# New orders of work on four engines in the last stage of a four-stage token kernel

### What is the reference?

```python
h = h + _L1_ffn_ref(_layernorm(h), ...)

def _L1_ffn_ref(x, sW1, sb1, sW2, sb2, sW3, sb3, eW1, eb1, eW2, eb2, eW3, eb3, gW, gb):
    # _shared_mlp: relu(x W1 + b1), relu(. W2 + b2), . W3 + b3   (64 -> 64 -> 128 -> 64)
    # _experts_mlp: the same for each of 4 experts               (64 -> 128 -> 64 -> 64)
    all_out = _experts_mlp(x, eW1, eb1, eW2, eb2, eW3, eb3)
    shared = _shared_mlp(x, sW1, sb1, sW2, sb2, sW3, sb3)
    gates = jax.nn.softmax(x @ gW + gb, axis=-1)
    topv, topi = jax.lax.top_k(gates, TOPK)            # 2 of 4
    topw = jax.nn.softmax(topv, axis=-1)
    sel = jnp.take_along_axis(all_out, topi[:, :, None, :], axis=-1)
    return shared + jnp.sum(sel * topw[:, :, None, :], axis=-1)
```

### Which lines change?

No operation is added or dropped. On TensorE the third layer is in two parts: `third_shared` (shared expert and biases) at the end of the step before, `third_weighed` (the two weighed products) in the old step. The second layer of the shared expert moves to the beginning of the next step, and the first layers 0 and 1 of group i+1 are issued at the end of step i. Each of the other engines has a new order too. `exists`, `wait` and the functions that are called are the same as before. At the beginning of the stage VectorE's step -1 is replaced by `choose` 0 and 1 of group 0, and two waits on the stage before (`s_raw`, `s_v`) stand earlier.

```diff
-        def third(g, p):
+        def third_shared(g, p):
...
-            pe.wait_ge(s_z, 2 * g + 2)
             pe.wait_ge(s_a2, 3 * g + 3)
+            pe.wait_ge(gate.s_wt, g + 1)
...
+        def third_weighed(g, p):
+            if not exists(g):
+                return
+            pe.wait_ge(s_z, 2 * g + 2)
             for j in range(2):
...
```

TensorE's step:

```diff
         def steps(i, p):
             q = 1 - p
-            first(i, p, 0)
-            first(i, p, 1)
-            third(i - 2, p)
+            second(i - 1, q, 2)
             first(i, p, 2)
-            second(i, p, 0)
-            first(i, p, 3)
+            third_weighed(i - 2, p)
             if exists(i - 1):
 
                 wait(pe, n.added, i - 2)
                 gate.turn(pe, i - 1, bank[TB_])
+            first(i, p, 3)
             if exists(i + 1):
 
                 wait(pe, gate.s_dve, gate.OPS * i + 1)
                 n.turn_by_halves(pe, i + 1, q, bank[XB])
+            second(i, p, 0)
+            spread(i - 1, q, 0)
             first(i, p, 4)
-            spread(i - 1, q, 0)
+            turn_outputs(i - 2, p)
             second(i, p, 1)
-            spread(i - 1, q, 1)
-            turn_outputs(i - 2, p)
-            second(i, p, 2)
             if exists(i + 1):
                 pe.wait_ge(s_xt, i + 2)
                 gate.multiply(pe, i + 1, xt[:, q, :], bank[XB])
+            first(i + 1, q, 0)
+            spread(i - 1, q, 1)
+            first(i + 1, q, 1)
+            third_shared(i - 1, q)
...
```

ScalarE's step:

```diff
         def steps(i, p):
             q = 1 - p
-            first(i, p, 0)
             if exists(i):
                 gate.exponentiate(act, i)
+            first(i, p, 2)
+            if exists(i - 1):
+
+                wait(act, s_y, i - 2)
+                gate.place(act, i - 1, q, k.columns(TB_))
             if exists(i - 2):
...
-            first(i, p, 2)
-            second(i, p, 0)
-            if exists(i - 1):
-
-                wait(act, s_y, i - 2)
-                gate.place(act, i - 1, q, k.columns(TB_))
             if exists(i + 1):
...
             first(i, p, 4)
+            second(i, p, 0)
             second(i, p, 1)
-            second(i, p, 2)
             if exists(i):
                 gate.tanh(act, i)
+            first(i + 1, q, 0)
             n.high_by_scalar(act, i + 2, p)
+            second(i, p, 2)
...
```

GpSimd's step:

```diff
         def steps(i, p):
+            n.low(pool, i + 1, 1 - p)
             n.root(pool, i + 2, p)
             if exists(i):
                 gate.weigh(pool, i)
-            n.low(pool, i + 2, p)
...
```

VectorE's step:

```diff
         def steps(i, p):
             q = 1 - p
-            choose(i, 0)
+            weigh(i - 2, p, 1)
+            n.scale(dve, i + 1, q)
+            choose(i, 2)
             first(i, p, 1)
-            choose(i, 1)
-            n.stats(dve, i + 2, p, (0, 1))
-            choose(i, 2)
-            n.stats(dve, i + 2, p, (2,))
-            choose(i, 3)
-            n.stats(dve, i + 2, p, (3,))
-            choose(i, 4)
+            n.stats(dve, i + 2, p)
             n.aggregate(dve, i + 2, p, (0,))
-            choose(i, 5, 6)
+            choose(i, 3, 4)
             first(i, p, 3)
-            choose(i, 7, 8)
             n.aggregate(dve, i + 2, p, (1,))
-            choose(i, 9)
+            choose(i, 5)
+            n.aggregate(dve, i + 2, p, (2,))
+            choose(i, 6, 7, 8, 9)
             weigh(i - 1, q, 0)
-            choose(i, 10, 11)
-            n.aggregate(dve, i + 2, p, (2,))
-            n.centre(dve, i + 2, p)
-            choose(i, 12)
-            weigh(i - 1, q, 1)
-            choose(i, 13)
+            choose(i, 10, 11, 12)
             if exists(i - 2):
...
+            choose(i, 13)
+            n.centre(dve, i + 2, p)
             choose(i, 14)
-            n.scale(dve, i + 2, p)
-
-        return steps
+            choose(i + 1, 0, 1)
+
+        return steps, choose
```

More of the change, by code:

```diff
@@ L1818, in left_first_to_tensor, with left_to_tensor @@
         pe.wait_ge(s_xt, NG)
-    def left_to_tensor(pe):
         pe.wait_ge(s_raw, NG)
         pe.wait_ge(s_v, NG)
+    def left_to_tensor(pe):
         pe.wait_ge(s_er, NG)
@@ L1914, in spread @@
             last.then_inc(s_wb, 1)
-        def third(g, p):
+        def third_shared(g, p):
+            if not exists(g):
+                return
+            pe.wait_ge(s_a2, 3 * g + 3)
+            pe.wait_ge(gate.s_wt, g + 1)
+            wait(pe, s_yt, g)
+            for s in range(2):
+                cols = slice(s * (N // 2), (s + 1) * (N // 2))
+                nc.tensor.matmul(bank[YB][s * D:(s + 1) * D, 0:N // 2], w3[:, 0, :], h2[:, p, 0, cols], start=True, stop=False)
+            for s in range(2):
+                cols = slice(s * (N // 2), (s + 1) * (N // 2))
+                for m, w in enumerate((k.hi["fb3"], k.lo["fb3"])):
+                    nc.tensor.matmul(bank[YB][s * D:(s + 1) * D, 0:N // 2], w[:, :], gate.wt[:, p, cols], start=False,
+                                     stop=False)
+        def third_weighed(g, p):
             if not exists(g):
@@ L1919, in third @@
             pe.wait_ge(s_z, 2 * g + 2)
[L1920 to L1931, removed]
             for j in range(2):
@@ L2294, in _ @@
         def _(dve):
-            (head, a, second_half, a_normalise, a_add), (e, e_choose, e_moments), (t, moments, clip), m = (
+            (head, a, second_half, a_normalise, a_add), (e, e_choose, e_moments), (t, moments, clip), (m, m_choose) = (
                 stage.vector(dve) for stage in stages)
@@ L2326, in _ @@
             t(NG - 2, 0)
-            m(-1, 1)
             t(NG - 1, 1)
+            m_choose(0, 0, 1)
             m(0, 0)
```

### Where does the old version spend its time?

The page is one execution under the profiler, slowest core; times in us unless marked ns, Lnnn a source line. Parts: engine busy times, 40 slices in busy tenths (PEclk is TensorE's granted clock), DMA queues, the critical chain, the costliest instruction groups (busy, mean ns, idle before and its releaser), DMA issues.

```text
span 993.2 us, 39206 instructions
## 1 busy us (share of the span) xinstructions
PE 927.4 (93%) x12132; PEld 721.1 (73%) x12132; DVE 828.5 (83%) x3296; ACT 769.7 (77%) x1939; POOL 501.4 (50%) x1009
## 2 busy tenths in 40 slices
PE   3498999999989999999999999989999899999996
PEld 1255666666658999999999998868888566666664
DVE  0686799999987888888888788879999888888884
ACT  1475899999977878788878878778998677777774
POOL 1664688878853232323233333337888444455441
PEclk9699999999989999999999999999999999999999
DMA  5800000000002223222232223210000000000000
GB/s 207 265 26 7 4 2 0 0 0 0 1 2 65 65 63 88 67 62 63 79 76 62 63 66 89 67 33 1 0 0 2 5 16 15 15 15 15 14 15 20
DMA packets 17988, 41.15 MB, mean 41 GB/s; under 512 B 5190, under 2 KB 8806, under 8 KB 17126
## 3 DMA queue, kind: packets, MB, share of 16 engines
q1 hardware_dynamic: 17344, 40.17, 13.8%
q10 hardware_dynamic: 576, 0.13, 0.1%
HBM read 36.34 MB, written 3.43 MB: 40 GB/s over the span
## 4 chain that ended last, share of the span: by engine, by line
PE 55%; issue 5%; DVE 5%; ACT 4%; POOL 1%; DVEq 1%; ACTq 0%; POOLq 0%
PE bank L1368 16%; PE bank L1388 16%; PE bank L1902 5%; PE bank L1881 3%; PE bank L1912 2%; PE bank L1631 2%; PE bank L1656 2%; PE bank L1152 2%; ACT m_wt L1301 2%; PE bank L1947 1%; PE bank L1403 1%; ACT m_h L1987 1%; PE bank L1668 1%; ACT m_h L1996 1%; DVE stats L232 1%
## 5 line engine op out<-in xcount | busy, mean ns | idle before, releaser
L1451 ACT ACTIVATE e_hidden<-bank,consts 128x372 f32<-128x372 f32 x512 | 264.4, 567 | 69.3 <-PE bank L1368 66.2
L1388 PE MATMUL bank<-e_hidden,consts 128*64 128x186 f32 x2048 | 210.4, 321 | 0.0
L1368 PE MATMUL bank<-x_columns,w_hi 128*64 128x372 f16 x1024 | 170.6, 322 | 0.0
L1368 PE MATMUL bank<-x_columns,w_lo 128*64 128x372 f16 x1024 | 170.1, 322 | 0.0
L358 POOL TENSOR_TENSOR norm_parts<-normed,norm_parts 93x256 f16<-93x256 f32 x128 | 86.0, 672 | 157.4 <-DVE norm_parts L340 115.1
L1388 PEld LDWEIGHTS bank<-e_hidden,consts 128*64 128x64 f32 x2048 | 156.1, 136 | 6.6 <-DVE e_sum L1501 0.3
L270 POOL TENSOR_TENSOR var_eps<-variances,eps 93x4 f32<-93x4 f32 x96 | 38.2, 398 | 202.0 <-DVE variances L258 183.6
L1501 DVE SCALAR_TENSOR_TENSOR e_weighed<-bank,consts,e_weights 128x186 f32<-128x186 f32 x192 | 70.0, 406 | 42.1 <-PE bank L1388 38.4
L274 POOL TENSOR_TENSOR rstd<-var_eps,neghalf 93x4 f32<-93x4 f32 x96 | 98.8, 1029 | 7.5
L232 DVE BATCH_NORM_STATS2 stats<-residual 93x6 f32 (+1 forms) x512 | 83.9, 208 | 19.8 <-DMA residual<-tokens 19.1
L941 POOL TENSOR_TENSOR a_kmask<-a_k,consts 128x752 f32<-128x752 f32 x64 | 91.5, 1451 | 10.7 <-issue 7.8
(11 more groups left out here) (227 smaller groups left out, 2570.7 us busy)
## 6 DMA issues: line engine op xcount, KB each, us to landing
e_weights<-weights_by_expert SPq DMA_DIRECT2D x128, 186.0 KB, 3.6
pixels<-in_x SPq DMA_DIRECT2D x4, 1536.0 KB, 8.6
out<-residual SPq DMA_DIRECT2D x32, 93.0 KB
residual<-in_txt SPq DMA_DIRECT2D x2, 1232.0 KB
consts<-in_f SPq DMA_DIRECT2D x1, 2418.5 KB, 23.7
weights_by_expert<-e_wt SPq DMA_DIRECT2D x64, 5.8 KB
consts<-in_f SPq DMA_DIRECT2D x1, 500.5 KB, 3.8
residual<-tokens SPq DMA_DIRECT2D x12, 32.0 KB, 2.1
```

The source lines that it names most:

```text
L1368: last = nc.tensor.matmul(bank[HB[c % AHEAD]][s * D:(s + 1) * D, 0:N], w[:, c * 128 + s * D:c * 128 + (s + 1) * D], xt[:, p, 0:N], start=m ...
L1388: last = nc.tensor.matmul(of_pair(YB[j % 2])[s * D:(s + 1) * D, e, :], w2[:, c, :], hid[:, c % RING, s * HALF:(s + 1) * HALF], start=c % 2 ...
L1451: nc.scalar.activation(hid[:, c % RING, :], bank[HB[c % AHEAD]][:, 0:N], ACT.Gelu, bias=b1[:, c:c + 1], scale=1.0 / WS0).then_inc(s_g, 1)
```

### What were the times without the change?

| | before |
|---|---|
| median of three runs | 994.1 us |
| profiled execution | 995.0 us, span 993.2 us |
| mean granted TensorE clock | 0.977 of full |
| busy in the span: PE, VectorE, ScalarE, GpSimd | 93%, 83%, 77%, 50% |
| last stage (about 782 to 993 us) in 850 to 870 us: PE, VectorE, ScalarE, GpSimd | 19.46, 17.63, 14.94, 9.96 us of 20 |

### What did the forecast say?

TensorE was taken to bound the last stage, with VectorE next: 0.39 us saved in each of about 30 groups is 11.7 us, plus under 0.5 us in the tail; 994.1 minus 12 gives 982 us, range 977 to 988.

### Faster or slower?

Faster: a run takes 1.6% less time than it did.

| | before | after |
|---|---|---|
| median | 994.76 us (4 runs) | 978.56 us (976.46 to 983.09, 4 runs) |
| ratio | | 0.9843, 95% interval [0.9813, 0.9873] |
| profiled execution, span | 995.0, 993.2 us | 976.46, 974.6 us |
| mean granted TensorE clock | 0.977 | 0.980 |

The change makes the kernel faster by 1.6% (1.3 to 1.9%), about 16 us.

A forecast was written before the change was run, and what follows sets the result against it.

The forecast's parts named there:

- both of its gaps: TensorE's waits in a group: 0.3 us before the first spread (ScalarE's copy), 0.17 us before the second (VectorE's weighing).
- That TensorE sets the pace and loses about 0.5 us in a group in front of the two spreads: Last stage: a group of four batches takes TensorE 6.46 us; without the waits before both spreads, about 5.97 us.
- That TensorE's gaps close by the work put into them: Over 1.1 us of work before the first spread and some 1.9 us between spreads should close both waits.
- That VectorE ends as the slower engine, at 6.0 to 6.1 us: Last stage: VectorE, busy 5.7 us in a group, is the next bound; a group falls from 6.46 to about 6.07 us.
- The estimate of 0.1 us for each dependent pair side by side: VectorE's new order puts more dependent small operations together (3 and 4, 0 and 1, 6 to 9), 0.1 us each.
- The 0.6 us of VectorE's idle time in a group: VectorE's waits for TensorE's banks and GpSimd's root, read as 5.6, 3.1 and 2.6 us in some 15.5 groups.
- The tail was forecast to give under 0.5 us: At the kernel's end the third layer's shared part leaves the final chain, saving under 0.5 us.
- The strongest rival, a norm that reaches TensorE late and a group of 6.6 us: Next norm's operations straddle two steps, VectorE's dependent chains lengthen: kernel 998 us; chance of slower 0.08.

### Why the prediction held, and which of its steps did not

The main cause: the change lets TensorE run the last stage's groups without a gap, 5.93 us each inside an unrolled body instead of 6.45, 6.00 instead of 6.50 in the mean with the loop's turns; over 30 groups these are 14.8 of the 18.6 us between the two profiled spans. It takes TensorE's and VectorE's new orders together. The kernel before took 994.8 us. With only VectorE's old order put back the kernel after the change took 999.2 us, slower than before; with only TensorE's old order put back (both of its gaps closed) it took 987.4 us; with all the new orders, 978.6 us. ScalarE had its new order in all three, and no run tried it apart.

**The forecast was 982 us, with 977 to 988; the median is 978.6 us.** The forecast gain of 12 us was about three quarters of the measured 16. That it came so near is in part luck: the groups gave 14.8 us of span where 11.7 were forecast, the tail 1.7 where under 0.5 was forecast, and 2 us more came at the beginning of the stage and between its last two groups, where nothing was forecast.

**That TensorE sets the pace and loses about 0.5 us in a group in front of the two spreads: right.** Its arithmetic was forecast to take 5.97 us; after the change a group takes 5.93 us with every matmul behind the last.

**That TensorE's gaps close by the work put into them: this step failed.** The prediction took work put ahead of the waits as the cause, and the other engines' orders as a cost or a risk. With just the two moves that fill the gaps in the kernel before (second layer 0 behind the turns, the outputs' turn ahead of the second spread) the kernel took 989.9 us, 5 us less than before, and a group 6.34 us. With the first alone a group took 6.57 us and the time did not fall, as the next norm's low part now came too late. With those moves the shared second layer, its eviction by ScalarE, the tanh behind it, GpSimd's gate weights and low part, and TensorE's turn of the norm stand in one ring; in the trace of such a kernel it measured 6.36 us, the length of the group. A branch through VectorE (second spread, second weighing, the gate's last two operations) ended 0.26 us earlier than the tanh. The change cuts both: ScalarE takes the tanh ahead of the shared second layer's eviction, and VectorE takes the gate's operations 13 and 14 and the next group's first two ahead of the second weighing. That VectorE's cut is needed is shown by the run without it, where TensorE waited 0.46 us in a group for the gate parts. ScalarE's part is read from the traces: GpSimd starts 0.17 us behind the tanh in the kernels with the old order, and behind VectorE's last gate operation in those with the new one. How much of the 16 us it is worth stays open. The Trainium skill, "PSUM — Partial Sum Buffer", section "Engine vs sequencer instructions", calls the queues of ScalarE, VectorE and GpSimd strict first-in, first-out. The traces agree: with VectorE's old order the 0.92 us that it waited at the weighing were passed on to gate operations that needed nothing of it.

**That VectorE ends as the slower engine, at 6.0 to 6.1 us: mis-sized.** This made the forecast gain 0.39 us in a group where 0.49 was measured. The estimate of 0.1 us for each dependent pair side by side was fair (gate operations 3 and 4 start 0.20 us apart, where two that do not depend on each other started 0.09 apart before). But nothing was set against it for what became cheaper: the first operation on the statistics took 507 ns in the mean before and 164 ns after. VectorE's busy time for a group did not move (17.73 of 20 us at 6.50 us a group, 19.29 of 20 at 6.00: both 5.8 us) and stays under TensorE's 5.93. The 0.6 us of VectorE's idle time in a group that the prediction reads follows from 3.7, 3.1 and 2.6 us of waits; the 5.6 us that it cites in place of 3.7 would give 0.7. The sum does not use it.

**What of VectorE does bind shows at the loop's turns, which the prediction left out.** Once in four groups, after the change, VectorE has no instruction for 0.54 us. Before, two groups at a turn took 6.53 and 6.62 us instead of 6.45, 0.25 us in all; after, 6.28 and 6.08 instead of 5.93, 0.5 us. The new order has made the hole itself: in the kernel before, the last operation of a body is the scale of a norm (L328), and the first one of the next body follows its end by 0.05 us.

```profile
876.48 0.42 DVE L328 TENSOR_TENSOR normed<-centred,rstd 93x256 f32<-93x256 f32 x1 [0.16 <-POOL rstd L274]
876.95 0.17 DVE L1166 SCALAR_TENSOR_TENSOR m_logits<-bank,consts 93x16 f32<-93x16 f32 x1
```

The timelines after the change show how the 0.54 us reach TensorE, which finds the first layers' bank and the norm's low part late:

```profile
868.79 0.54 DVE L2059 TENSOR_TENSOR m_h2w<-m_h,bank 128x372 f32<-128x372 f32 x1 [0.54 <-issue]
869.25 0.41 DVE L328 TENSOR_TENSOR normed<-centred,rstd 93x256 f32<-93x256 f32 x1
...
869.69 0.59 DVE L2051 TENSOR_SCALAR m_h<-bank,consts 128x372 f32<-128x372 f32 x1
...
870.19 0.67 POOL L358 TENSOR_TENSOR norm_parts<-normed,norm_parts 93x256 f16<-93x256 f32 x1 [0.45 <-ACT norm_parts L350]
...
870.34 0.35 PE L1881 MATMUL bank<-x_columns,fw_hi 128*64 128x372 f16 x2
...
870.91 0.36 PE L375 MATMUL bank<-consts,norm_parts 93*64 93x93 f16 x8
```

**The tail was forecast to give under 0.5 us and gave 1.7.** The shared part of the third layer, 0.47 us, did leave the last chain. It needs no place of its own for that, only not to wait for the weighing: with the shared part moved back directly ahead of the weighed part, but without that wait, the tail stayed at 8.9 us. Most of the rest is TensorE's clock. Before, the last weighed part took 1.46 us and the last turn of the outputs 1.12 us; after, 0.85 and 0.66 us. This is no chance of two executions: in all five profiled kernels whose shared part waits for the weighing the granted clock fell to 0.50 there, and in all four whose shared part runs ahead of it the clock stayed at 1.00. The stretches around them (us; busy PE, PEld, DVE, ACT, POOL; granted clock; DMA), of the kernel before and then of the kernel after:

```profile
984.00:988.00 4.00, 2.97 (x26) 1.90 (x26) 1.40 (x3) 0.20 (x1) 0.00 (x0) 0.73 0.06 20
```

```profile
967.00:971.00 4.00, 3.04 (x36) 1.87 (x34) 1.61 (x4) 0.42 (x1) 0.00 (x0) 1.00 0.08 26
```

**The strongest rival, a norm that reaches TensorE late and a group of 6.6 us, named a real danger.** It did not come about in the change itself, where GpSimd's low part is late only at the loop's turns. But a late low part is what the move of second layer 0 alone met (6.57 us), and with VectorE's old order in the kernel after the change the late gate parts made a group of 6.76 us.

### What carries over to other kernels?

When a gap in the bound engine's order is filled with other work, follow the engine that it waited for to the next thing it delivers: what was filled here came back as a wait for the norm's low part. An operation that waits for a late result must not stand ahead of work that needs nothing of it; here TensorE's filled gaps alone gave 5 of 16 us, all the new orders but TensorE's, with its gaps filled, less than half of the gain (0.9927 of the time before, against 0.9843), and all but VectorE's nothing at all (1.0052). Where an engine waits for two others, look in the trace which of them comes last: here it was the tanh and not the gate's last operation, and only with the tanh moved did the other one count. And where a second engine is within 0.2 us of the bound one in a group (here 5.8 against 5.93), look at what it has to do just before the loop turns: with a long operation there the turn left it 0.05 us without work, with a short one 0.54.

### What did the runs show of the hardware?

A turn of the loop left VectorE without an instruction for 0.54 us in the kernel after the change, between two groups where it had work waiting. In the kernel before it was 0.05 us, behind an operation of 0.42 us where the new order has one of 0.17 us. The Trainium skill, "Advanced Engine Details and Errata", section "Control Flow Timing", puts a compare-and-branch at about 108 ns; the gap in the trace is five times that. What else fills it was not tried.

The same small operation on the statistics (93x8, both inputs in SBUF) took 507 ns in the mean before and 164 ns after the change, with the same shape. The traces show what the longer one waits for. It starts while GpSimd computes the low part (L358) and ends 0.01 to 0.03 us behind it, in each of the 24 groups from 800 to 955 us of the kernel before and likewise in the five other kernels that have VectorE's old order of the statistics:

```profile
852.46 0.67 POOL L358 TENSOR_TENSOR norm_parts<-normed,norm_parts 93x256 f16<-93x256 f32 x1
852.64 0.51 DVE L246 TENSOR_TENSOR means_squares<-stats 93x8 f32<-93x8 f32 x1
```

In the new order four statistics instructions in a row (0.59 us) run beside the low part, and the operation behind them starts when the low part is all but done.

TensorE's clock fell in the last microseconds of the kernel before. From 982 to 985 us TensorE was busy for 0.36, 0.35 and 0.42 us of each; the granted clock was 0.94 in the next microsecond and 0.50, the 1.2 GHz level, from 986 us on. After the change it was busy for 0.37 us of the microsecond from 966 and for 0.98 of the next one, and the clock stayed at 1.00, the 2.4 GHz level, to its last matmul.
